# The inverse roots of the layer norms, made by GpSimd with a power or by VectorE with a chain of 13

### What is the reference?

```python
def _layernorm(x, g, b):
    mu = x.mean(-1, keepdims=True)
    var = ((x - mu) ** 2).mean(-1, keepdims=True)
    return (x - mu) * jax.lax.rsqrt(var + EPS) * g + b
...
for i in range(DEPTH):
    h = _layernorm(x, ln1_g[i], ln1_b[i])
    x = x + _linear_attn(h, Wq[i], Wk[i], Wv[i], Wo[i], bo[i])
    h = _layernorm(x, ln2_g[i], ln2_b[i])
    x = x + (jax.nn.gelu(h @ W1[i] + b1[i], approximate=False) @ W2[i] + b2[i])
```

### Which lines change?

A constant tile of -0.5 is added. VectorE stops at the variances for the layers' norms and signals; GpSimd adds epsilon, raises to the power -0.5, multiplies the mean by it and negates. In GpSimd's program these four stand at fixed places among the gathers. The chain on VectorE stays for the norm of the input and for the ten in the part after the layers.

```diff
--- before.py
+++ after.py
@@ -201,6 +201,7 @@
         mv = sb("mv", [P, 2, NT, 2])
         rstd = sb("rstd", [P, 2, NT])
         nmr = sb("nmr", [P, 2, NT])
+        minus_half = sb("minus_half", [P, NT])
         rstd_x = sb("rstd_x", [P, NT])
         nmr_x = sb("nmr_x", [P, NT])
         nr_v = sb("nr_v", [P, NT])
@@ -322,6 +323,7 @@
                                                       sem("contextT_read"), sem("M_done"), sem("M_read"))
         at_done, at_free = sem("attention_done"), sem("attention_read")
         ln1_ok, ln2_ok = sem("layer_norm_1_ready_by_group"), sem("layer_norm_2_ready_by_group")
+        var1_ok, var2_ok = sem("variances_1_ready_by_group"), sem("variances_2_ready_by_group")
         h_done, hg_ok, y_done, y_free = sem("hidden_done"), sem("gelu_done"), sem("ffn_done"), sem("ffn_read")
 
         hd_in, hd_used = sem("first_runs_loaded"), sem("boundary_ready")
@@ -490,7 +492,10 @@
             gp.memset(b2_full[:, :], 0.0).then_inc(gn, 1)
             gp.iota(steps15[:, :], pattern=[[1, WAYS]], base=1, channel_multiplier=0, allow_small_or_imprecise_dtypes=True).then_inc(gn, 1)
 
+            order.link(gp.memset(minus_half[:, :], -0.5))
+
             def gather_queries(b):
+
                 if b >= 2:
                     gp.wait_ge(e_q_used, b - 1)
                 for t in range(T):
@@ -520,6 +525,16 @@
                 gp.indirect_dma_start(out=dst_rows[:, i % G, :], out_offset=None, in_=dst_tab,
                                       in_offset=bass.IndirectOffsetOnAxis(ap=part_i[:, i:i + 1], axis=0)).then_inc(d_in[i % G], 16)
 
+            def inv_std(s, first, last):
+
+                n = slice(first * G, last * G)
+                order.link(gp.tensor_scalar(rstd[:, s, n], mv[:, s, n, 1], EPS, None, ALU.add))
+                order.link(gp.tensor_tensor(rstd[:, s, n], rstd[:, s, n], minus_half[:, n], ALU.pow))
+                order.link(gp.tensor_tensor(nmr[:, s, n], mv[:, s, n, 0], rstd[:, s, n], ALU.mult))
+                gp.tensor_scalar(nmr[:, s, n], nmr[:, s, n], -1.0, None, ALU.mult).then_inc((ln1_ok, ln2_ok)[s], last - first)
+
+            gp.wait_ge(var1_ok, NG)
+            inv_std(0, 0, NG)
             gp.wait_ge(e_prep, 1)
             gp.wait_ge(gp_stored, TABLES_STORED)
             gp.memset(chunks[:, :, C:2 * C, 128:CW], 1.0).then_inc(mix_start, 1)
@@ -530,15 +545,30 @@
                 gather_keys_and_values(b)
 
             for L in range(LAYERS):
+
                 for i in range(NT):
+                    if L and i == 1:
+                        gp.wait_ge(var1_ok, L * NG + NG)
+                        inv_std(0, NG - 1, NG)
                     gathers_behind(EDGES["a", L, i])
                 for x in range(len(CHUNKS)):
                     gathers_behind(EDGES["k", L, x])
                 for i in range(AHEAD):
+                    if i == G:
+                        gp.wait_ge(var2_ok, L * NG + 1)
+                        inv_std(1, 0, 1)
                     gathers_behind(EDGES["c", L, i])
                 for i in range(NT):
+                    ready = 1 if i == 0 else (i + AHEAD) // G if i % G == G - 1 and i + AHEAD < NT else 0
+                    if ready:
+                        gp.wait_ge(var2_ok, L * NG + ready + 1)
+                        inv_std(1, ready, ready + 1)
+                    if L + 1 < LAYERS and i == NT - G + 1:
+                        gp.wait_ge(var1_ok, (L + 1) * NG + NG - 1)
+                        inv_std(0, 0, NG - 1)
                     gathers_behind(EDGES["f", L, i])
             gathers_behind(EDGES["end",])
+
 
             gp.wait_ge(ctx_done, LAYERS)
             gp.iota(iota_row[:, :], pattern=[[1, P]], base=0, channel_multiplier=0, allow_small_or_imprecise_dtypes=True).then_inc(gn, 1)
@@ -679,8 +709,7 @@
             mark(nc.vector.memset(mv[:, 0, :, 0], 0.0))
             link(nc.vector.tensor_tensor(mv[:, 0, :, 1], mv[:, 0, :, 1], rstd[:, 0, :], ALU.mult))
             link(nc.vector.tensor_tensor(mv[:, 0, :, 1], mv[:, 0, :, 1], rstd[:, 0, :], ALU.mult))
-            inv_std(0, 0, NT)
-            v.sem_inc(ln1_ok, NG)
+            v.sem_inc(var1_ok, NG)
 
             link(nc.vector.tensor_scalar(part_f[:, :], part_f[:, :], float(EPP), -1.0 - NO_RUN, ALU.mult, ALU.add))
             link(nc.vector.tensor_tensor(end_f[:, 0:NT], part_f[:, :], upto[:, :], ALU.add))
@@ -851,8 +880,7 @@
                     if i % G == G - 1:
                         need(n)
                         aggregate(1, i // G)
-                        inv_std(1, i - G + 1, G)
-                        v.sem_inc(ln2_ok, 1)
+                        v.sem_inc(var2_ok, 1)
 
                 def fed(i):
                     v.wait_ge(y_done, L * NT + i + 1)
@@ -867,10 +895,7 @@
                         if i % G == G - 1:
                             need(n)
                             aggregate(0, i // G)
-                        if i in (NT - G - 1, NT - 1):
-                            first = 0 if i < NT - 1 else NT - G
-                            inv_std(0, first, i + 1 - first)
-                            v.sem_inc(ln1_ok, (i + 1 - first) // G)
+                            v.sem_inc(var1_ok, 1)
 
                 for i in range(AHEAD):
                     attended(i)
```

### What does the profiler show before the change?

The page is one execution under the profiler, slowest core; times in us unless marked ns, Lnnn a source line. Parts: engine busy times, 40 slices in busy tenths (PEclk is TensorE's granted clock), DMA queues, the critical chain, the costliest instruction groups (busy, mean ns, idle before and its releaser), DMA issues. The chain is left out here.

```text
span 1914.2 us, 26047 instructions
## 1 busy us (share of the span) xinstructions
PE 1586.4 (83%) x8843; PEld 1288.0 (67%) x8843; DVE 1340.8 (70%) x3104; ACT 941.7 (49%) x2482; POOL 1156.4 (60%) x874
## 2 busy tenths in 40 slices
PE   2897765999977699997766899997666999569999
PEld 1344445999844589995435799964455999459998
DVE  6776786677689776775887577778873666576813
ACT  0114523666654266574442566654334767238543
POOL 0326675778888677787676577888754777240100
PEclk9898987999999799998888899998888999789999
DMA  6566464556675545657555455685596555320002
GB/s 136 146 182 171 123 159 117 147 152 168 165 197 145 155 129 156 160 158 177 152 135 147 131 158 137 173 198 156 147 196 159 141 160 157 102 49 1 1 1 68
DMA packets 209507, 263.78 MB, mean 138 GB/s; under 512 B 119557, under 2 KB 158313, under 8 KB 209376
## 3 DMA queue, kind: packets, MB, share of 16 engines
q0 software_dynamic: 148128, 164.73, 34.5%
q1 hardware_dynamic: 61248, 97.40, 18.5%
HBM read 190.42 MB, written 70.70 MB: 136 GB/s over the span
## 5 line engine op out<-in xcount | busy, mean ns | idle before, releaser
L497 POOL DMA_INDIRECT QWB<-q_tab,dst_i x400 | 534.9, 1337 | 204.3 <-issue 109.7
L504 POOL DMA_INDIRECT KV<-kv_tab,src_i x400 | 538.7, 1347 | 192.2 <-issue 116.7
L1294 PE MATMUL bank<-hT,w_big 128*128 128x125 f32 x4000 | 471.5, 277 | 0.0
L1294 PEld LDWEIGHTS bank<-hT,w_big 128*128 128x128 f32 x4000 | 461.6, 194 | 0.3
L1303 PE MATMUL bank<-w_down,hg 128*125 128x256 f32 x2000 | 453.3, 380 | 0.0
L1303 PEld LDWEIGHTS bank<-w_down,hg 128*125 128x125 f32 x2000 | 366.7, 188 | 50.5
L1095 ACT ACTIVATE hg<-bank,b_mix 128x125 f32<-128x125 f32 x800 | 226.7, 373 | 70.2 <-PE bank L1294 69.7
L1341 PE MATMUL bank<-w_qkv,hT 128*125 128x512 f32 x400 | 206.9, 643 | 0.0
L1336 PE MATMUL bank<-w_qkv,hT 128*125 128x256 f32 x400 | 116.2, 416 | 74.1 <-DVE qe L797 47.6
L1084 ACT ACTIVATE hT<-bank,ln 128x125 f32<-128x125 f32 x200 | 90.2, 451 | 157.5 <-PE bank L1278 154.9
L758 DVE SCALAR_TENSOR_TENSOR S<-S,same 125x264 f32<-125x264 f32 x320 | 158.8, 496 | 11.3
(11 more groups left out here) (226 smaller groups left out, 2130.7 us busy)
## 6 DMA issues: line engine op xcount, KB each, us to landing
log<-S SPq DMA_DIRECT2D x80, 595.0 KB
QWB<-q_tab,dst_i POOLq DMA_INDIRECT x400, 4.3
KV<-kv_tab,src_i POOLq DMA_INDIRECT x400, 5.8
log<-S SPq DMA_DIRECT2D x80, 69.1 KB
w_big<-in_L_mix_W SPq DMA_DIRECT2D x4, 1024.0 KB, 10.9
w_down<-in_L_mix_W SPq DMA_DIRECT2D x4, 1024.0 KB, 18.3
kv_tab<-kvs SPq DMA_DIRECT2D x5, 577.5 KB
xm<-in_x SPq DMA_DIRECT2D x5, 560.0 KB
```

The source lines that it names most:

```text
L497: gp.indirect_dma_start(out=Q[:, b % 2, t, :], out_offset=None, in_=q_tab, in_offset=bass.IndirectOffsetOnAxis(ap=dst_i[:, b * T + t:b * T ...
L504: gp.indirect_dma_start(out=KV[:, b % 2, t, :], out_offset=None, in_=kv_tab, in_offset=bass.IndirectOffsetOnAxis(ap=src_i[:, b * T + t:b * ...
L1294: ins = mm(psH(i, half)[:, k, :], w_big[:, c, (4 * half + k) * 128:(4 * half + k + 1) * 128], columns_in[:, c, :], start=(c == 0), stop=(c ...
```

### How long did it take before?

| | before |
|---|---|
| median of 3 runs | 1910.03 us |
| the profiled execution, its own time | 1915.95 us |
| its span in the trace | 1914.2 us |
| mean granted TensorE clock | 0.926 |
| TensorE busy | 1586.4 us (83%) |
| VectorE busy | 1340.8 us (70%), 3104 instructions |
| ScalarE busy | 941.7 us (49%) |
| GpSimd busy | 1156.4 us (60%), 874 instructions |
| chains of inverse roots (lines 577 to 584) | 38 of 13 instructions, 33 of them over 5 columns |

### What was expected?

The bound differed by stage: TensorE in feed-forward, VectorE in attention. Gains of 10.6 us (attention) and 3 us (boundaries) made 13.6 us, less 2 for hops and late gathers: 1898.5 us, range 1889 to 1909.

### What happened to the run time?

New time over old: 1.0218, so slower.

The changed kernel takes 1950.26 us (median of 4 runs, 1945.80 to 1951.08) against 1909.49 us before in the same comparison: a ratio of 1.0218, 95% interval 1.0191 to 1.0245, so about 41 us slower. The trace of after is of an execution of 1948.4 us span, near its median; the trace of before spans 1914.2 us and is of an execution of 1915.95 us, longer than any of 20 later runs of that kernel (median 1906.62 us, 1902.21 to 1913.34), so the two traces show only 34.2 us of the loss.

A forecast was written before the change was run, and what follows sets the result against it.

The forecast's parts named there:

- one of VectorE's chains per layer lies on the path in the attention stage: Attention stage: the first group's inverse-root chain delays VectorE's edge product by 2.66 us per layer; moving it wins 10.6 us.
- each of three layer boundaries would win 1 us: Layer ends: the last group's chain stands ahead of the next layer's first query rows; moving it wins about 1 us each.
- nothing changes at the start: First layer's start: a chain remains there, now on GpSimd instead of VectorE, so no gain or loss was counted.
- two batches of slack: GpSimd's four small operations, 27 times, should hide in its free time; a later gather has two batches to spare.
- The strongest way to the other side: Attention and key stages: slow GpSimd powers delay gathers, 3 us at 8 places less 10 won, about 1924 us; slower: 0.09.

### Why was the prediction wrong?

It forecast 1898.5 us, 12 us faster, and the kernel took 1950.3, 41 us slower and far outside the range of 1889 to 1909. The main cause: GpSimd's queue of gathers was already full in the second halves of the feed-forward stages (in each of the first three, some 200 us long, it had 11 to 18 us of room, nearly all in the first half), so the chains put into it, 71 us of work in all and 15 in such a stage, made the gathered rows late. With 26 of the 27 chains (that of the start left out) given to GpSimd as mere load, results read by nobody and VectorE's own chains kept, the kernel took 1960.7 us against 1906.6, 54 us more. That is 13 us more than the change itself lost, and the attention stages, which the change made 9 to 12.5 us shorter, can account for most of this difference; that the two add up so is an estimate.

- That one of VectorE's chains per layer lies on the path in the attention stage, worth 2.66 us each and 10.6 in all: right in mechanism, and in size within the stage. The product came 2.48 us sooner after the variances in the second layer, and the four stages took 114.5 us after the change where the traces with the chain on VectorE have 123.6 to 127.0. With only these four chains moved the kernel took 1902.3 us, 0.2% faster (ratio 0.9978, 0.9962 to 0.9993), so even this part alone brought less at the end than it won in its stage.
- That each of three layer boundaries would win 1 us, since a chain goes from VectorE: failed. The boundaries grew by 12.7 us together in the traces. The chain was gone, but VectorE stood still 15.7 us for late key rows at the second layer's end.
- That nothing changes at the start: failed by a little. The first query matmul came 2.4 us later. A chain of 25 columns takes GpSimd 5.6 us and VectorE 2.7.
- **The step that failed:** "It is free between its last key gather and 669.86 ... So the added work should hide; a later gather has two batches of slack." That was read from one gap of 3.36 us in the attention stage, where GpSimd waits for VectorE, and held to be true of the feed-forward stages, where 16 of the 20 chains of the second norm and the three of 20 columns stand. Even that gap was mostly VectorE's own chain: with the chain gone, VectorE freed the query buffer 0.45 us after the last key gather, and the gathers behind GpSimd's chain came 2.0 us late. The row of the feed-forward window that the forecast itself used for TensorE showed GpSimd with 36 instructions and 49.3 us busy in 60; each gather is followed by 0.30 us of issue that is not counted as busy, and 49.3 + 36 x 0.30 = 60.1 us. The "two batches of slack" were being used up already: at the ends of the first three of these stages the gathers of before started 10 to 12 us late, and in the whole kernel VectorE waited 46.6 us for gathered rows, a number of the profile page before. After the change they started 16 to 18 us late there, and the waits were 111.4 us.
- The strongest way to the other side named the right mechanism, gathers late behind a slow power, but put it in the attention and key stages, and sized it at 24 us, 14 net of the 10 won. With a product in the power's place the kernel took 1915.3 us (ratio 1.0037), so the power's duration makes some 32 us of the 41, and even with a second operation as cheap as that the whole change loses 8.6 us.
- What the forecast lacked besides: a late gather can also meet other traffic. With the next layer's weights loaded 39 to 70 us later the changed kernel took 1937.7 us against 1906.4, a loss of 31 us in place of 41, and the kernel before did not change (1904.5, ratio 1.0002). The intervals of the two losses overlap a little, so this share is likely and not certain.

"DMA: Bandwidth & Descriptors" of the Trainium skill, section "SWDGE vs HWDGE vs iDMA", says that for transfers issued from GpSimd software on its cores computes the descriptors. The traces fit this: a gather of 125 rows takes 1.21 to 2.56 us of GpSimd's time (1.36 in the mean) and 0.30 us more before the next, so the 800 gathers of the changed kernel are 1,089 us busy and have 230 us of issue between them. "GPSIMD Engine Reference" of the Trainium skill, section "Engine selection", advises VectorE over GpSimd for an elementwise add, product or maximum on a tile. The runs agree, for a reason of this kernel: even with a product in the power's place the move lost 8.6 us, since the queue of gathers was full.

Open is where the one moved chain per layer loses again what it won: 8 to 11 us in the attention stages of the traces, 4.3 us in the medians.

### What carries over to other kernels?

Before work is moved to an engine that issues gathers, its room has to be read in the very stage where the work will run, with the issue gaps added to its busy time: 82% busy with 0.30 us behind each of 36 gathers was 100% full. A sign of it stands on the page of before: if a consumer already waits for a gather's data (46.6 us here), its issuer may be late already, and work put ahead of its gathers can come back as time: here 67 us of operations read by nobody cost 54 us. Lateness in a prefetch queue adds up unseen while slack lasts and is paid at the stage's end, so extra work is likely to cost most ahead of the last gathers: here 27 us of it in seven chains, three of them standing there, made 29 us of the loss, and 42 us in the 20 others 12 us net. That is one kernel's count, and no run here moved a chain within its stage.

### What did the runs show of the hardware?

- A power on GpSimd took 1.20 us for 5 columns of 125 partitions (the median; the longest took 2.33), 3.57 to 3.70 us for 20 and 4.37 us for 25, about 0.16 us a column ((4.37 - 1.20) / 20), where a product of 5 columns took 0.20 us and one of 25 columns 0.24 us. VectorE's chain of 13 took 2.5 us for 5 columns and 2.7 us for 25, so GpSimd's four operations were on a par for 5 columns (2.2 us) and twice as long for 25 (5.6 us).
- Gathered rows that ran beside two loads of 1 MB were used 13.0 us after the last instruction of their gather at the second layer's end, and 6.8 us after it with these loads moved away (10.3 and 4.6 us at the first layer's end); both times VectorE was waiting for them.
- A gather of 125 rows kept GpSimd busy 1.36 us in the mean (1.21 to 2.56), with 0.30 us behind it that no busy time shows.
- VectorE was busy 59 us less, and the kernel took 41 us more.
